# State scan of a decoder kernel: states divided by their step, one scan of 512 columns over the projected x

## The edit

The state is kept divided by its step, g = h / delta, so that g(t) = g(t-1) * sigA * delta(t-1)/delta(t) + x(t). The second input of the scan is then the projected x itself, in SBUF, and the first is a matrix per unit and chunk: the decay of each channel times the ratio of steps of each token, an outer product that TensorE forms in PSUM from high and low parts. A ratio of zero at the first token of each sequence separates the two sequences, so that one scan covers 512 columns. The sums over the channels are multiplied by the steps afterwards, on VectorE. The ratios are made once per half: step, reciprocal, both spread to a row layout on ScalarE, eight transposes, a copy, a product, and a split into high and low parts. The two copies that brought the projected x back to tokens on the partitions, and the transposes before them, are gone. Some of the work threaded between the units moves by one unit.

```diff
-            def transposes3(n):
-
-                for name in ("s_scaled_a", "s_scaled_p"):
-                    pe.wait_ge(sem(name), n + 1)
+            def decays(n):
+
+                q, half, j = scan_unit(n)
+                if n % 16 == 0:
+                    pe.wait_ge(sem("s_ratio"), 2 * half + 2)
...
                 for c in range(DC):
                     m = 2 * n + c
                     if m >= 4:
                         pe.wait_ge(sem("s_scan"), m - 3)
-                    for i in range(4):
-                        last = pe.transpose(bank[m % 4][:, i * P:(i + 1) * P],
-                                            scaled[:, n % 4, i, c * P:(c + 1) * P], ident[:, :])
-                    last.then_inc(sem("s_uT"), 1)
+                    mm(bank[m % 4][:, :], decay_pick[32 * j:32 * j + 32, q, c * P:(c + 1) * P],
+                       ratio_parts[half][32 * j:32 * j + 32, :], start=True, stop=True).then_inc(sem("s_uT"), 1)
...
             def step_done(half):
...
-                tt(small[:, 3, cols], small[:, 2, cols], small[:, 1, cols], ALU.add).then_inc(sem("s_delta"), 1)
+                stt(small[:, 3, cols], small[:, 1, cols], TINY, small[:, 2, cols], ALU.max, ALU.add
+                    ).then_inc(sem("s_delta"), 1)
+                dve.wait_ge(sem("s_delta"), 2 * half + 1)
+                dve.reciprocal(small[:, 1, cols], small[:, 3, cols]).then_inc(sem("s_delta"), 1)
+
+            def ratios(half):
+
+                dve.wait_ge(sem("s_turned"), 2 * half + 2)
+                dve.wait_ge(sem("s_spread"), 4 * half + 3)
+                earlier, inverse = (v.rearrange("p (b t) -> p b t", b=2) for v in
+                                    (step_rows[half], bank[(0, 5)[half]][:, :]))
+                tt(ratio[:, :, 1:S], earlier[:, :, 0:S - 1], inverse[:, :, 1:S], ALU.mult).then_inc(sem("s_ratio"), 1)
+
+            def parts_of_ratios(half):
+
+                dve.wait_ge(sem("s_spread"), 4 * half + 4)
+                both = ratio_parts[half]
+                stt(both, ratio.rearrange("p b t -> p (b t)"), low_r, both.bitcast(f32), ALU.mult, ALU.add
+                    ).then_inc(sem("s_ratio"), 1)
...
-                for b in range(2):
-                    at = slice(b * S, (b + 1) * S)
-                    last = dve.tensor_tensor_scan(
-                        hs[:, G % 2, c, j, at], decay[:, c, 4 * q + j:4 * q + j + 1].broadcast_to([P, S]),
-                        bank[m % 4][:, at], 0.0, ALU.mult, ALU.add)
-                last.then_inc(sem("s_scan"), 1)
+                dve.tensor_tensor_scan(hs[:, G % 2, c, j, :], bank[m % 4][:, :], xpT[:, c, half * HALF:(half + 1) * HALF],
+                                       0.0, ALU.mult, ALU.add).then_inc(sem("s_scan"), 1)
+
+            def weigh_sums(half):
+
+                dve.wait_ge(sem("s_z"), 4 * (half + 1))
...
+                tt(zT[half], bank[6 + half][:, :], step_rows[half], ALU.mult).then_inc(sem("s_zT"), 1)
...
-            for w in range(2):
-                dve.wait_ge(sem("s_xp_t"), w + 1)
-                cp(x_p[:, 2 * w:2 * w + 2, :], bank[(3, 0)[w]][:, :].rearrange("p (i d) -> p i d", i=2)
-                   ).then_inc(sem("x_p"), 1)
             step_done(0)
+            ratios(0)
+            parts_of_ratios(0)
...
             softplus(0)
+            steps_spread(0)
+            inverses_spread(0)
             heads_out(1)
+            steps_out(0)
+            fold_out(3)
+            high_of_ratios(0)
             for n in range(SCAN_UNITS):
-                scale_tokens(act, n, (0, 1), lambda o, i, a: af(o, i, ACT.Copy, scale=a), "s_scaled_a")
...
             for n in range(SCAN_UNITS):
-                scale_tokens(pool, n, (2, 3), lambda o, i, a: pool.tensor_scalar(o, i, a, 1.0, ALU.mult, ALU.mult),
-                             "s_scaled_p")
```

More of the change, by code:

```diff
@@ L103, in build @@
         vecs = sb("vecs", [P, 8, 2])
[L104 to L107, removed]
+        small = sb("small", [P, 8, 128])
+        decay = sb("decay", [P, D + 8])
+        decay_pick = sb("decay_pick", [P, 4, D], f32r)
         wBT = sb("wBT", [P, DC, ST])
@@ L198, in build @@
         xpT = view(A, 0, [P, DC, T])
-        x_p = view(A, 2048, [P, NT, D])
+        step_tok = view(A, 2048, [P, 4 * 4, 32])[:, :, 0:16].rearrange("p g (k q) -> p g k q", k=4)
+        inverse_tok = view(A, 2560, [P, 4 * 4, 32])[:, :, 0:16].rearrange("p g (k q) -> p g k q", k=4)
+        step_turn = view(A, 2048, [P, 2, HALF])
+        step_rows = [view(A, at, [P, HALF]) for at in (3072, 14336)]
+        ratio_parts = [view(A_rounded, at, [P, HALF]) for at in (3584, 14848)]
         hs = view(A, 4096, [P, 2 * DC * 4, 2 * S]).rearrange("p (h c j) t -> p h c j t", h=2, c=DC)
-        scaled = view(A, 12288, [P, 4, 1024]).rearrange("p r (i d) -> p r i d", i=4)
         zT = [view(free_P, 0, [P, HALF]), view(C, 5824, [P, HALF])]
         half_bias = view(free_P, 1024, [P, D])
+        ratio = view(free_P, 512, [P, 2, S])
+        pick, high_a, low_a, high_r, low_r = ([decay[:, D + q:D + q + 1] for q in range(4)],
+                                              *(decay[:, D + k:D + k + 1] for k in range(4, 8)))
+        TINY = 1e-18
         zsel = view(C, 2560, [P, 4, 32])
@@ L265, in build @@
             "ld_out": ("wo", "ctxT"), "ld_fold": ("w_uqT", "w_ukT", "w_uvT", "w_o"),
-            "ld_ffn": ("w1", "vT", "uw", "w2s", "vecs", "rows", "wBT", "seg", "wgateT", "sel_e"),
+            "ld_ffn": ("w1", "vT", "uw", "w2s", "vecs", "wBT", "seg", "wgateT", "sel_e"),
             "ld_scan": ("pinT", "poutT", "Cw2", "half_bias"),
@@ L282, in build @@
         SCAN_UNITS = 2 * ST
[L284 to L297, removed]
         AT_ONCE = {"a4_": 1}
@@ L840, in _ @@
                 up(k)
-            loaded(pe, "w1", "w2s", "vT", "uw", "rows")
+            loaded(pe, "w1", "w2s", "vT", "uw")
             def hidden(half):
@@ L1002, in step_sizes, with steps_by_state, inverses_by_state @@
                 last.then_inc(sem("s_pre"), 1)
-            def tokens_back(half):
-                for w in range(2):
[L1007 to L1013, removed]
-            def transposes3(n):
-                for name in ("s_scaled_a", "s_scaled_p"):
-                    pe.wait_ge(sem(name), n + 1)
+            def steps_by_state(half):
+                pe.wait_ge(sem("s_spread"), 4 * half + 1)
+                for i in range(4):
+                    last = pe.transpose(bank[(3, 4)[half]][:, i * P:(i + 1) * P], step_turn[:, 0, i * P:(i + 1) * P],
+                                        ident[:, :])
+                last.then_inc(sem("s_turned"), 1)
+            def inverses_by_state(half):
+                pe.wait_ge(sem("s_spread"), 4 * half + 2)
+                for i in range(4):
+                    last = pe.transpose(bank[(0, 5)[half]][:, i * P:(i + 1) * P], step_turn[:, 1, i * P:(i + 1) * P],
+                                        ident[:, :])
+                last.then_inc(sem("s_turned"), 1)
+            def decays(n):
+                q, half, j = scan_unit(n)
+                if n % 16 == 0:
+                    pe.wait_ge(sem("s_ratio"), 2 * half + 2)
+                if n == 0:
+                    pe.wait_ge(sem("const_p"), 5)
                 for c in range(DC):
@@ L1105, in _ @@
             step_sizes(0)
-            tokens_back(0)
             weights_by_head(1)
+            steps_by_state(0)
             fold(3)
+            inverses_by_state(0)
             low_rank(4)
             mixing(4)
-            pe.wait_ge(sem("s_soft"), 1)
-            pe.wait_ge(sem("x_p"), 2)
+            fold(4)
             for n in range(SCAN_UNITS):
-                transposes3(n)
+                decays(n)
                 if n % 4 == 1 and n > 4:
@@ L1120, in _ @@
                     state_sums(n // 4 - 1)
-                if n < 2:
-                    fold(4 + n)
+                if n == 0:
+                    fold(5)
                 if n < 3:
@@ L1132, in _ @@
                     in_proj(1, (n - 11,))
-                if n == 14:
+                if n == 13:
                     step_sizes(1)
-                    tokens_back(1)
                 if n == 15:
+                    steps_by_state(1)
+                    inverses_by_state(1)
+                if n == 16:
                     loaded(pe, "w_kvc", "w_kr", "w_dq")
-                    pe.wait_ge(sem("x_p"), 4)
+                    pe.wait_ge(sem("s_spread"), 4 + 4)
                     key_latents(0)
                     key_latents(1)
-                if n == 16:
+                if n == 17:
                     latents_by_token()
                     key_ropes(0, 0)
-                if n == 17:
+                if n == 18:
                     key_ropes(0, 1)
-                if n == 18:
+                if n == 19:
                     pe.wait_ge(sem("kr_out"), 2)
                     outputs(0)
-                if n == 19:
+                if n == 20:
                     key_ropes(1, 0)
-                if n == 20:
```

(75 more changed lines are left out.)

36 lines of the change are left out of this document (17 added, 19 removed).

## The program it belongs to

```python
x_proj = x @ proj_in_w.T + proj_in_b
delta = softplus(x_proj @ B_w.T)                 # one step per token and state
sigA = sigmoid(A)                                # 256 channels x 16 states
def step(h, inp):
    x_t, d_t = inp
    h = h * sigA + x_t[:, :, None] * d_t[:, None, :]
    y_t = h.sum(axis=1) @ C_w.T + D_param * x_t  # sum over the channels
    return (h, y_t)
...
y = y @ proj_out_w.T + proj_out_b
return y + x
```

## Where the time went without the edit

| | |
|---|---|
| median of the runs | 686.73 us |
| span of the profiled execution | 684.2 us |
| PE busy | 641.5 us (94%) |
| DVE busy | 474.7 us (69%) |
| ACT busy | 357.9 us (52%) |
| POOL busy | 342.4 us (50%) |
| DVE on the scans, 128 of them | 76.6 us, first start 196.4, last start 303.4 |
| scaling, ACT and POOL, 64 each | 28.3 us and 30.0 us |
| share of the chain that ended last: PE, DVE | 52%, 7% |

### Its profile

How to read it: one execution, slowest core, us unless ns; L and a number is a source line. 1 busy time by engine, 2 the same in 40 slices (tenths; PEclk the granted TensorE clock), 3 DMA queues, 4 the chain that set the end, 5 groups by cost and what they waited for, 6 DMA issues and landing times.

```text
span 684.2 us, 12927 instructions
## 1 busy us (share of the span) xinstructions
PE 641.5 (94%) x4572; PEld 506.6 (74%) x4572; DVE 474.7 (69%) x1123; ACT 357.9 (52%) x824; POOL 342.4 (50%) x477
## 2 busy tenths in 40 slices
PE   8989989999989799888999999999999999999995
PEld 6856667868757555556788888886679888888884
DVE  6577668867458878998777868775375666665556
ACT  4656536363355257356888988875542222222224
POOL 5326424411127739645786766866344444444421
PEclk9999999999999899999999999999999999999998
DMA  7000007000100200000011120100202111111001
GB/s 258 3 3 2 2 2 302 10 1 6 42 0 1 79 1 16 1 1 9 24 27 30 31 95 25 27 23 1 70 23 70 47 47 47 46 47 47 1 1 62
DMA packets 15954, 26.21 MB, mean 38 GB/s; under 512 B 3921, under 2 KB 10674, under 8 KB 15506
## 3 DMA queue, kind: packets, MB, share of 16 engines
q1 hardware_dynamic: 15602, 25.12, 11.6%
q10 hardware_dynamic: 288, 0.26, 0.1%
HBM read 20.78 MB, written 1.05 MB: 32 GB/s over the span
## 4 chain that ended last, share of the span: by engine, by line
PE 52%; DVE 7%; ACT 2%; issue 1%; POOL 0%; POOLq 0%; ACTq 0%; DVEq 0%
PE psum L525 35%; PE psum L1221 5%; PE psum L1232 4%; PE psum L586 4%; DVE A L1687 4%; DVE stats L1374 1%; PE psum L1043 1%; DVE x_tok L1371 1%; PE psum L1034 1%; PE psum L1055 1%; PE psum L1075 1%; ACT probs L1942 0%; PE psum L1024 0%; PE psum L1204 0%; PE psum L543 0%
## 5 line engine op out<-in xcount | busy, mean ns | idle before, releaser
L525 PE MATMUL psum<-parts 128*128 128x512 f32 (+2 forms) x1407 | 245.5, 329 | 5.0 <-ACT A L2184 1.8
L525 PEld LDWEIGHTS psum<-parts 128*128 128x128 f32 (+1 forms) x1407 | 212.0, 190 | 33.8 <-ACT A L2184 4.5
L2303 ACT ACTIVATE A<-psum 128x512 f32<-128x512 f32 x44 | 26.3, 598 | 115.5 <-PE psum L525 115.5
L1687 DVE TENSOR_TENSOR_SCAN A<-decay,psum 128x256 f32<-128x256 f32 x128 | 76.6, 663 | 13.2 <-PE psum L1024 13.0
L1818 DVE TENSOR_TENSOR A<-A,psum 128x512 f32<-128x512 f32 x44 | 30.2, 687 | 70.6 <-ACT A L2303 58.4
L1942 ACT ACTIVATE probs<-probs,neg_max 128x256 f32<-128x256 f32 x128 | 63.8, 500 | 27.2 <-DVE neg_max L1445 26.9
L1445 DVE CUSTOM_DVE_ANT_0 probs<-psum,ctxT 128x256 f32<-128x256 f32 x128 | 48.8, 419 | 32.3 <-PE psum L525 32.2
L2390 POOL TENSOR_SCALAR probs<-probs,row_rec 128x256 f32<-128x256 f32 x128 | 61.6, 499 | 15.0 <-DVE row_rec L1454 12.0
L525 PE MATMUL psum<-parts,A_rounded 128*128 128x256 f32 x372 | 56.4, 285 | 0.8 <-DVE A_rounded L1583 0.8
L525 PEld LDWEIGHTS psum<-parts,A_rounded 128*128 128x128 f32 x372 | 49.2, 190 | 2.9 <-issue 1.5
L1856 DVE TENSOR_TENSOR parts<-A,parts 128x512 fp32r<-128x512 f32 x44 | 48.9, 1112 | 0.1
(11 more groups left out here) (283 smaller groups left out, 1251.3 us busy)
## 6 DMA issues: line engine op xcount, KB each, us to landing
A<-in_experts SPq DMA_DIRECT2D x12, 384.0 KB, 3.2
C<-in_experts SPq DMA_DIRECT2D x10, 384.0 KB, 3.0
C<-parts_plain SPq DMA_DIRECT2D x108, 32.0 KB, 1.8
A<-in_w_o SPq DMA_DIRECT2D x1, 2048.0 KB, 13.2
x_tok<-in_x_tok SPq DMA_DIRECT2D x1, 1024.0 KB, 6.2
ctxT<-in_ctxT SPq DMA_DIRECT2D x1, 1024.0 KB, 9.9
A<-in_w_uqT SPq DMA_DIRECT2D x1, 768.0 KB, 7.0
out<-x_tok SPq DMA_DIRECT2D x6, 128.0 KB, 1.9
```

The lines of the kernel that those rows point to most:

```text
L525: ins = mm(o, left[l], right[r], start=first and n == 0, stop=last and n == 2, skip_group_check=True)
L1687: last = dve.tensor_tensor_scan(hs[:, G % 2, c, j, at], decay[:, c, 4 * q + j:4 * q + j + 1].broadcast_to([P, S]), bank[m % 4][:, at], 0.0 ...
```

## Forecast, written ahead of the run

VectorE was taken to bound 270 to 305 us, and waits for transposes the stretch before. 9 us less waiting, less 3 for the late start, less 1 of VectorE work, gave about 5 us gain: 681.7 us, between 677 and 687.

## Measured

Run time went up by 1.2%.

The changed kernel took 696.48 us, the median of its runs, against 686.91 us for the kernel before in the same series. The ratio is 1.0122, with a 95% interval of 1.0087 to 1.0156: slower by about 1.2%.

A forecast was written before the change was run, and what follows sets the result against it.

The forecast's parts named there:

- The freed TensorE would fill VectorE's holes: Scans before 270 us: TensorE reaches a scan's input sooner; of 13.0 us waiting for transposes, some 9 go.
- GpSimd's scaling gone, the layernorm ahead of the second half waits less: Ahead of the second half: GpSimd loses all its scaling, so the layernorm waits less for it; no separate size given.
- One scan of 512 columns costs 0.05 us less than two of 256: Scans on VectorE: cost per column stays, one start per pair goes; 0.05 us in 1.17, or 3 us for 64.
- VectorE's own work grows by 1 us: VectorE: products, weighing of sums, splits and reciprocals add about 5 us; scan starts and two copies go; balance 1 us more.
- The first scan comes 3 us later and costs 3 us: Start of the scans: the chain to the ratios puts the first scan 3 us after 196.43, taking 3 from the gain.
- The second half starts at about 253.5: Second half's scans: with some 9 us of waiting gone, they start at about 253.5 instead of 256.89.
- The way to the other side: Start of both halves: longer chain to the ratios stops VectorE 4 to 5 us each; 689 us; slower had 0.14.

## Afterwards

### Why the prediction was wrong

**The main cause** of the measured 9.6 us is TensorE's clock in the stage of the scans. The change takes 256 transposes on all 128 rows away and puts 64 matmuls on 32 rows in their place, and adds waits for the ratios. TensorE works less in between, and its granted clock falls to 1.2 GHz again and again: from 190 to 320 us its mean is 0.82 of full speed instead of 0.96. The other work of TensorE in that stretch, on which the scans wait in turn, then takes up to twice as long; eight matmuls went from 3.67 to 6.16 us. With the 64 matmuls on 128 rows instead of 32 (same number, order, columns and waits), the kernel took 690.7 us instead of 696.5, at a mean clock of 0.978 in its profile instead of 0.964 (0.89 instead of 0.82 from 190 to 320 us): 5.8 us of the loss came back with the part of the clock that came back. That run also changed the values of the decays, each a mean of four, and no run parts this from the rows. Taking three quarters of the transposes out of the kernel before lowered the clock from 190 to 320 us from 0.96 to 0.89 and won nothing, 687.3 us. The Trainium skill, in "TensorE: Matmul & The Clock Gate", section "What's actually happening", says that the clock is throttled by default and that activity releases it; both runs agree, the clock being higher in the one with more of the array at work, and lower in the one with less work.

**Two smaller causes** were measured one by one, at a clock that from 190 to 320 us stayed at 0.83 to 0.84 for 0.82. The second half's scans start behind a longer chain (step, reciprocal, spreading, transposes, copy, product, split): without the second chain the kernel took 692.4 us. Part of that is order: eight matmuls that ran inside the wait ahead of the second half now run behind it, and with four of them back it took 693.6 us. Neither run is free of the clock: behind the second half's start TensorE was at its lower level for 3.4 us in both, instead of 10. And GpSimd, freed of its scaling, now splits weights just while VectorE normalises the last tiles, which holds VectorE up for 2.3 us longer than before; with the split put behind, 693.9 us, of which 1 to 2.6 us can be called gain, depending on whether it is taken against the kernel before in the same series or by the medians. The intervals of all three runs overlap with that of the changed kernel, so these causes rest on the waits in the traces more than on the times. The gains overlap with each other and with the clock, since the lower clock came behind gaps of TensorE; they are not to be added.

Point by point:

- *The freed TensorE would fill VectorE's holes, and 9 of 13.0 us of waiting for transposes would go.* This is the step that failed. The wait of the scans is 13.0 us after as before. With the decay matmuls on all 128 rows, and so at a higher clock, it was 9.6 us; with four of the key latents' matmuls back ahead of the second half, 8.4. The forecast counted TensorE's time at the clock that the rows showed with the transposes in it, and left out that their removal changes the clock.
- *GpSimd's scaling gone, the layernorm ahead of the second half waits less.* It did (0.71 us for 2.43), and the normalisations began no sooner, 233.08 for 232.94. GpSimd's split of weights ahead of them began 2.9 us later than before, as soon as TensorE's mixing matmuls were done, and held it until 231.57, though the last statistics were ready at 230.13. What freed GpSimd did do besides was to collide with the normalisations.
- *One scan of 512 columns costs 0.05 us less than two of 256.* Right: successive scans stand 1.12 us apart (5.67 us for five, less 1.20 for the last, over four), where a pair took 1.17. By the Trainium skill, "DVE: opcode table, instruction layouts, handler registers and perf-mode slots", section "Datapath and trigger behaviour", the scan runs at half throughput; the trace roughly agrees, 1,202 ns against 687 ns for a product of as many columns.
- *VectorE's own work grows by 1 us.* Its busy time grew by 4.1 us (474.7 to 478.8), of which 2.3 us are the normalisations held up. The rest, 1.8 us, is near. The split took 0.73 to 0.75 us, not the 1.11 it was priced at.
- *The first scan comes 3 us later and costs 3 us.* It came 7.0 us later, and by the normalisations at 233 us nothing of that was left. That is not the same as costing nothing: 2.9 us of it were left where GpSimd's split began, and they used up the 2.7 us that GpSimd gained from there on by doing no scaling. What an earlier first scan would have been worth, no run tried.
- *The second half starts at about 253.5.* It started at about 259.96, where the kernel before had 256.89; that is the longer chain, the held-up normalisations and matmuls at half clock together, and how much each gave was not parted.
- *The way to the other side: the chain stops VectorE at the start of both halves, 689 us.* The side was right, and at the second half the mechanism too, with some 4 us, the clock behind the chain included; at the first half VectorE was stopped for longer, with nothing of it left at 233 us. The clock, the larger part, was in neither case of the forecast.

From the last scan's end, 8.8 us later (312.9 for 304.1), to the end of the span, 10.3 us later, there are another 1.5 us, which no run here explains.

### What to carry to other kernels

Before taking work off TensorE in a stage where another engine sets the pace, look at the granted clock of that stage and at what TensorE does between its waits: work that seems idle filler may hold the clock for the rest. If the replacement is thin, try the whole array for it where that costs no time; the run that did so here did not keep the kernel's numbers, and rows of zeros, which would, were not tried. And when an engine is freed, look at what it will do at once instead, and beside whom.

### What the runs showed of the hardware

- The granted clock went with how much of the array worked, not only with whether TensorE was busy: 64 matmuls of 512 columns with the same shortest duration (385 and 387 ns) went with a mean clock of 0.964 to 0.966 on 32 rows, and 0.973 to 0.978 on 128 rows (with other values in them).
- Two normalisations on VectorE, 0.71 us alone, took 3.35 us beside two GpSimd operations of 2.48 us together on other tiles. The Trainium skill, "SBUF — State Buffer", section "SBUF: two separate sides", has GpSimd and VectorE, where VectorE runs in a two-port mode or has two inputs in SBUF, share one pair of ports as an exclusive lock, held for a whole instruction. The trace agrees with such a lock, though it does not show the port mode of the normalisations: one of them took 2.64 us and ended only after both GpSimd operations, and the pair took 0.71 us again when GpSimd's work was put behind it.
- Ballast that raises the clock is not free: with all 256 transposes added the clock was 0.970 to 0.983 and the time 716.7 us.
